# Recurrence and mixture of experts on one core: zeros in DRAM stored later, shared loads begun singly, and a loop of units written out

**Profiler page.** How to read it: one execution, slowest core, us unless ns; L and a number is a source line. 1 busy time by engine, 2 the same in 40 slices (tenths; PEclk the granted TensorE clock), 3 DMA queues, 4 the chain that set the end, 5 groups by cost and what they waited for, 6 DMA issues and landing times.

```text
span 3243.7 us, 200611 instructions
## 1 busy us (share of the span) xinstructions
PE 2992.2 (92%) x81456; PEld 2815.4 (87%) x81456; DVE 2007.1 (62%) x11277; ACT 1549.0 (48%) x11117; POOL 439.3 (14%) x443
## 2 busy tenths in 40 slices
PE   6798999999999999999999999999999999999876
PEld 6688889999899999899889889999999899999754
DVE  5566666666666666666666666666666666666432
ACT  5455555455454444454445445545444444454211
POOL 0000001111111111011111101111111111111232
PEclk6688889999999999999999999999999999999988
DMA  6743433333333333333333333333333333333300
GB/s 213 275 137 120 126 112 106 104 92 101 104 94 96 98 103 96 88 106 101 98 96 92 101 90 99 98 101 98 98 101 95 98 101 101 106 101 93 108 24 1
DMA packets 139632, 338.50 MB, mean 104 GB/s; under 512 B 25949, under 2 KB 25949, under 8 KB 138720
## 3 DMA queue, kind: packets, MB, share of 16 engines
q1 hardware_dynamic: 115456, 275.09, 28.9%
q0 software_dynamic: 23264, 50.52, 5.3%
HBM read 275.90 MB, written 60.63 MB: 104 GB/s over the span
## 4 chain that ended last, share of the span: by engine, by line
PE 81%; DVE 7%; issue 5%; ACT 4%; DMA 3%; SPq 0%; DVEq 0%; POOL 0%; POOLq 0%; another core or an unknown queue 0%; ACTq 0%
PE zb L841 23%; PE zb L849 23%; PE shared_up L947 11%; PE tile_up_and_down L996 7%; PE tile_up_and_down L1010 5%; PE shared_down L960 4%; PE inputs_and_routes L905 3%; ACT hp L1111 2%; DVE pre L1278 2%; DVE hp L1285 2%; PE inputs_and_routes L983 1%; PE inputs_and_routes L996 1%; DMA tile_room<-in_L_cond_w 1%; DVE tile_room L1424 1%; DVE acc L1407 1%
## 5 line engine op out<-in xcount | busy, mean ns | idle before, releaser
L1111 ACT ACTIVATE hp<-pre 128x4 f16<-128x4 f32 x4096 | 824.5, 201 | 1483.2 <-DVE pre L1278 1474.8
L841 PE MATMUL zb<-hp,wh 128*128 128x32 f16 x32768 | 1159.6, 177 | 120.3 <-ACT hp L1111 81.7
L841 PEld LDWEIGHTS zb<-hp,wh 128*128 128x128 f16 x32768 | 1040.7, 97 | 210.2 <-ACT hp L1111 139.4
L849 PE MATMUL zb<-hp,wh 128*128 128x32 f16 x32768 | 1185.7, 177 | 32.6 <-issue 25.7
L849 PEld LDWEIGHTS zb<-hp,wh 128*128 128x128 f16 x32768 | 1011.8, 96 | 41.9 <-issue 30.2
L1285 DVE TENSOR_TENSOR hp<-hist,hp 128x4 f16<-128x4 f32 x4096 | 668.1, 164 | 545.3 <-ACT hist L1113 466.4
L1278 DVE TENSOR_REDUCE pre<-zb 128x4 f32<-128x12 f32 x4096 | 681.0, 170 | 518.2 <-PE zb L849 416.9
L1113 ACT ACTIVATE hist<-pre 128x4 f32<-128x4 f32 x4096 | 788.4, 193 | 0.0
L947 PE MATMUL shared_up<-x1p,stream 128*128 128x128 f16 x6144 | 462.0, 222 | 12.7 <-DMA stream<-shared_up_parts 10.4
L947 PEld LDWEIGHTS shared_up<-x1p,stream 128*128 128x128 f16 x6144 | 361.4, 98 | 16.2 <-DMA stream<-shared_up_parts 11.6
L1123 ACT ACTIVATE zb<-xw 128x8 f32<-128x8 f32 x2048 | 342.0, 167 | 0.0
(11 more groups left out here) (132 smaller groups left out, 1928.0 us busy)
## 6 DMA issues: line engine op xcount, KB each, us to landing
stream<-shared_up_parts SPq DMA_DIRECT2D x256, 512.0 KB
stream<-shared_down_parts SPq DMA_DIRECT2D x256, 256.0 KB
xn<-in_x SPq DMA_DIRECT2D x64, 128.0 KB
x_rows_all<-tile_room SPq DMA_DIRECT2D x4, 2048.0 KB, 10.2
tile_room<-in_L_cond_W1e SPq DMA_DIRECT2D x16, 512.0 KB, 4.0
tile_room<-in_L_cond_W2e SPq DMA_DIRECT2D x16, 512.0 KB, 3.9
out<-tile_room SPq DMA_DIRECT2D x4, 2048.0 KB, 11.4
x_rows_all<-acc SPq DMA_DIRECT2D x64, 128.0 KB, 2.6
```

What stands on the lines that cost most here:

```text
L841: nc.tensor.matmul(zs[:, to, j, 0:REP * B], wpart(wh, 1, k, (H * to + j) * P, P), h[:, k:k + 1, 0, :, 0].to_broadcast([P, REP, B]), start= ...
L849: mm = nc.tensor.matmul(zs[:, to, j, B:B + REP * B], wpart(wh, 0, k, (H * to + j) * P, P), h[:, k:k + 1, :, :, 0].to_broadcast([P, REP // ...
L1111: nc.scalar.activation(hp[:, s % 2, k, 0, :, :], pre[:, k, :, :], ACT.Tanh, scale=1.0 / WS)\
```

**Starting point.**

| | before |
|---|---|
| time, median of 3 | 3225.65 us (3219.3 to 3228.06) |
| the profiled execution | 3245.62 us, span 3243.7 us |
| TensorE busy | 2992.2 us (92%), 81456 products |
| VectorE, ScalarE, GpSimd busy | 62%, 48%, 14% |
| mean granted TensorE clock | 0.951 of full speed |
| DMA | 338.50 MB, mean 104 GB/s |
| the chain that ended last | TensorE 81%, VectorE 7%, issue 5%, ScalarE 4%, DMA 3% |

**Task.**

```python
# x: (2, 2048, 512) f32.  Layer 0: a tanh recurrence over the 2048 positions
xw = x @ Wx + b                       # Wx, Wh: 512 x 512
h_t = tanh(xw_t + h_{t-1} @ Wh)       # h_0 = cond
x = x + h
# Layer 1: mixture of experts over the 4096 tokens
shared = (silu(x @ w1) * (x @ w3)) @ w2                 # 512 -> 1024 -> 512
s = sigmoid(concat([x, cond]) @ router_W)               # 8 experts
top 2 experts of s + router_bias; gates = s_sel / sum(s_sel)
routed = sum over the 2 of gate * (gelu(x @ W1e) @ W2e) # 512 -> 512 -> 512
x = x + (shared + routed) / 3
```

**Change tried.** The zeros are stored by `sp_unit` beside later weight loads, the x1 rows' from the 19th and the output rows' from the 28th load on, instead of around the first ones, and only the last 1792 of 2048 rows of each batch row; the waits for them move to unit 4 and to the first gather. An up part's load begins when its own slot is free, no longer with its neighbour's after the pair; the plan has each part's products (`SU`, now 8 of half the size) wait for a load task of 7 us. The loop of units 12 to 23 is written out in Python, so waits and addresses are constants.

```diff
--- before.py
+++ after.py
@@ -384,9 +384,13 @@
                     for i in range(JC):
                         task("act", ("xw", i), 0.29, ("XW lo", 0))
                 if self.s:
+                    for j in range(JS):
+                        if j >= 2:
+                            task("pool", ("load", j), 7.0, ("SU", j - 2))
+                        task("pe", ("SU", j), 0.0565, ("SU", j - 1) if j else ("x1 lo", 0, 1),
+                             ("silu", j // 2 - 1, 1) if j >= 2 else None, ("load", j) if j >= 2 else None, count=2 * KC * 3)
                     for i in range(JP):
-                        task("pe", ("SU", i), 0.0565, ("x1 lo", 0, 1), ("silu", i - 1, 1) if i else None, count=4 * KC * 3)
-                        task("act", ("tanh", i), 0.37, ("SU", i))
+                        task("act", ("tanh", i), 0.37, ("SU", 2 * i + 1))
                         halves("silu", i, 0.42, ("tanh", i), ("hid lo", i - 1) if i else None)
                         task("act", ("hid hi", i), 0.42, ("silu", i, 1))
                         task("dve", ("hid lo", i), 0.42, ("hid hi", i))
@@ -570,6 +574,11 @@
         def w0_slice(w, c, q=0):
             return w[:, q * PART + c * (PART // 2):q * PART + (c + 1) * (PART // 2)]
+
+
+        ZERO_FROM = NE - 1
+        ZERO_X, ZERO_OUT = (19, 21, 23, 25), (28, 31, 34, 37)
+
         CONSTS = 11 + 2 * E
@@ -589,8 +598,10 @@
         def zero_rows(sp, rows, i, signal):
-            n = NTOK // 4 // P
-            sp.dma_start(rows[i * n * P:(i + 1) * n * P, :].rearrange("(p r) c -> p r c", r=n),
+
+            b, n = i // 2, (T - ZERO_FROM * U) // 2 // P
+            start = b * T + ZERO_FROM * U + i % 2 * n * P
+            sp.dma_start(rows[start:start + n * P, :].rearrange("(p r) c -> p r c", r=n),
                          yt.rearrange("p (o c) -> p o c", o=1).to_broadcast([P, n, C])).then_inc(signal, 16)
         def parts_store(sp):
@@ -615,7 +626,7 @@
         def rows_store(sp, m):
             sp.wait_ge(acc_set, (m + 1).v())
-            if not m.above(0):
+            if m.above(ZERO_FROM - 1) and not m.above(ZERO_FROM):
                 sp.wait_ge(rows_zero, 64)
             for b in range(B):
                 sp.dma_start(xrows.rearrange("(b t) c -> b t c", b=B)[b, ds((m * U).v(), U), :],
@@ -636,9 +647,8 @@
                         continue
                     if what == "acc":
                         rows_store(sp, m)
-                    if what == "SU" and (k + 1 < JP or further):
-                        for j in range(2 * k + 2, 2 * k + 4):
-                            up_load(sp, m if k + 1 < JP else n, j % JS)
+                    if what == "SU" and (k + 2 < JS or further):
+                        up_load(sp, m if k + 2 < JS else n, (k + 2) % JS)
                     if what == "SD" and (k + 4 < JS or further):
                         down_load(sp, m if k + 4 < JS else n, (k + 4) % JS)
                     if what == "XT" and x_next:
@@ -647,8 +657,10 @@
                         base_store(sp, m)
                 if prep and n.v() * U + s in STAGED:
                     stage_load(sp, STAGED[n.v() * U + s])
-                    if STAGED[n.v() * U + s] in (14, 15, 16, 17):
-                        zero_rows(sp, out_rows, STAGED[n.v() * U + s] - 14, out_zero)
+                    if STAGED[n.v() * U + s] in ZERO_X:
+                        zero_rows(sp, xrows, ZERO_X.index(STAGED[n.v() * U + s]), rows_zero)
+                    if STAGED[n.v() * U + s] in ZERO_OUT:
+                        zero_rows(sp, out_rows, ZERO_OUT.index(STAGED[n.v() * U + s]), out_zero)
         @block.sync
         def _(sp):
@@ -672,8 +684,6 @@
               .then_inc(lists_set, 16)
             for g in range(SHARED_JOBS + 2):
                 stage_load(sp, g)
-                if g in (3, 5, 7, 9):
-                    zero_rows(sp, xrows, (g - 3) // 2, rows_zero)
             parts_store(sp)
             x_load(sp, Num(2))
             sp.wait_ge(parts_out[0], 16)
@@ -684,9 +694,8 @@
                 down_load(sp, Num(0), j)
             for n in range(2 * LOOP):
                 sp_unit(sp, Num(n), plan_of(n), True, n > 0, prep=True)
-            with sp.Fori(2, 4) as q:
-                for c in range(LOOP):
-                    sp_unit(sp, Num(c, q, LOOP), plan_of(2 * LOOP + c), True, True)
+            for n in range(2 * LOOP, 4 * LOOP):
+                sp_unit(sp, Num(n), plan_of(n), True, True)
             for n in range(4 * LOOP, NU):
                 sp_unit(sp, Num(n), plan_of(n), True, n + 2 < NU)
             sp_unit(sp, Num(NU), plan_of(NU, 2), False, False)
@@ -732,6 +741,7 @@
                 pool.wait_ge(xg_ps, (t - 1).v())
             else:
                 pool.wait_ge(w_split, S0 + 2 * JOBS)
+                pool.wait_ge(rows_zero, 64)
             nc.gpsimd.reg_add(rows_end, never, NTOK - 1)
             nc.gpsimd.indirect_dma_start(out=xg[:, t.mod(2), :], out_offset=None, in_=xrows,
                                          in_offset=bass.IndirectOffsetOnAxis(ap=mb[:, slot(t), 0:1], axis=0),
@@ -810,9 +820,8 @@
...
@@ -1039,7 +1048,8 @@
                     if what == "LOG":
                         pe_logits(pe, m, lo, hi)
                     if what == "SU":
-                        pe_ups(pe, m, k, lo, hi)
+                        o = k % 2 * 2 * KC * 3
+                        pe_ups(pe, m, k // 2, o + lo, o + hi)
                     if what == "SD":
                         pe_downs(pe, m, k, lo, hi)
                     if what == "RANK":
```

More of the change, by code:

```diff
@@ L812, in _ @@
                 pool_unit(pool, Num(n), plan_of(n))
-            with pool.Fori(2, 4) as q:
-                for c in range(LOOP):
-                    pool_unit(pool, Num(c, q, LOOP), plan_of(2 * LOOP + c))
+            for n in range(2 * LOOP, 4 * LOOP):
+                pool_unit(pool, Num(n), plan_of(n))
             for n in range(4 * LOOP, NU):
@@ L1070, in _ @@
                 pe_unit(pe, Num(n), plan_of(n))
-            with pe.Fori(2, 4) as q:
-                for c in range(LOOP):
-                    pe_unit(pe, Num(c, q, LOOP), plan_of(2 * LOOP + c))
+            for n in range(2 * LOOP, 4 * LOOP):
+                pe_unit(pe, Num(n), plan_of(n))
             for n in range(4 * LOOP, NU):
@@ L1258, in _ @@
                 act_unit(act, Num(n), plan_of(n), prep=True)
-            with act.Fori(2, 4) as q:
-                for c in range(LOOP):
-                    act_unit(act, Num(c, q, LOOP), plan_of(2 * LOOP + c))
+            for n in range(2 * LOOP, 4 * LOOP):
+                act_unit(act, Num(n), plan_of(n))
             for n in range(4 * LOOP, NU):
@@ L1516, in _ @@
                 dve_unit(dve, Num(n), plan_of(n), prep=True)
-            with dve.Fori(2, 4) as q:
-                for c in range(LOOP):
-                    dve_unit(dve, Num(c, q, LOOP), plan_of(2 * LOOP + c))
+            for n in range(2 * LOOP, 4 * LOOP):
+                dve_unit(dve, Num(n), plan_of(n))
             for n in range(4 * LOOP, NU):
```

**Effect.** The edit saved 1.2% of the run time.

| | before | after |
|---|---|---|
| time, median | 3223.61 us (3218.62 to 3228.06, 6 runs) | 3185.16 us (3178.72 to 3190.49, 6 runs) |
| ratio, 95% interval | | 0.9879 (0.9861 to 0.9897) |
| span of the profiled execution | 3243.7 us | 3181.4 us |

The change made the kernel faster by 38.5 us, 1.2%; a time of 3210 us had been forecast, a gain of 16 us by its sum. The measured median lies just inside the low end of the range (3183), but the size of the gain was missed by more than a factor of two.

The account below looks back on a forecast made before the run. The prediction took TensorE, through the recurrence's chain, to bound the kernel. Gains of 5 us (zeros), 7 us (loads) and 4 us (loop) summed to 16 us, so 3210 us, range 3183 to 3235.

Parts of the forecast that it names:

- What bounds the kernel: Whole kernel: TensorE through the recurrence's chain, busy 92% of the span; only shortening a step or a stall inside one helps.
- the clock of units 0 and 1 would stay: Start of the kernel: the low clock there follows from the light work of units 0 and 1 and stays.
- The loads: Shared up parts: begun one by one, the second half megabyte no longer waits with the first; 7 of 10.4 us gained.
- its fill should hardly move: Side-work plan: the new load tasks follow products that need about as long, so TensorE time per step hardly changes.
- The loop: Written out, 12 of 33 units lose register arithmetic; half of a 0.7% gap, 8 us of 1,100, counted as 4 us.
- The zeros: Start of the kernel: moving them can give back 8.6 us of TensorE issue stalls; 5 us counted.
- will bring some of it back: Later steps: zeros spread over them return some of the 8.6 us of issue stalls, leaving a gain of 5 us.
- The sum: Whole kernel: gains of 5 + 7 + 4 = 16 us, so 3210 us.
- The forecast way to the slower side: Added load tasks squeeze side work into fewer steps: 0.5 us per step, 2 steps, 31 units, 30 us; slower 0.17.

**Why the kernel became faster, and why the prediction was short.**

The main cause is the new plan of the shared up parts. With the plan and the single loads put in alone the kernel took 3220.47 us against 3243.23 (22.8 us less); with the plan alone and two loads still begun together it took 3216.93 us against 3243.96 (27.0 us less). Second comes the loop: written out alone, it gave 3230.42 us against 3243.23 (12.8 us less). The zeros work the other way: moved alone, they made it 3261.32 us (18.1 us more), and the whole change with its zeros back in their old places took 3198.98 us against 3208.91 with them moved. The whole change gained 35.1 us when it was timed again beside its parts (3208.91 against 3243.96) and 38.5 us in the first measurement.

- **What bounds the kernel: right.** The prediction said that only what shortens a step or a stall in one moves the end. TensorE's own work stayed the same in all kernels (4720 products in units 2 and 3); what changed is its idle time, and its granted clock in units 2 and 3 (0.85 before, 0.91 with the new plan). That the clock of units 0 and 1 would stay was right as well: 0.70 before, 0.72 after.
- **The loads: right in direction, mis-sized, and put down to the wrong half of the edit.** The prediction took the 10.4 us that TensorE waited for the parts and counted 7 us, chiefly because the second load no longer waits with the first. It measured 22.8 us, and the single loads give no gain that can be told apart from loads in pairs (ratios 0.9933 and 0.9912, with intervals that overlap). The failed step is "its fill should hardly move": the fill indeed did not move, but from that the prediction took the plan to be neutral. The plan's order moved: in unit 2 the third pair of parts now begins five steps after the second ends, in place of three, and the waits for parts, of which 7.5 us stood just there (step 27 of units 1, 2 and 3), went from 10.4 us to none. A wait also costs more than its length: behind the one in unit 3 TensorE ran 4 us at half clock, with 105 products where 122 are usual. Of the 22.8 us the waits are 10.4; the rest is partly that clock (TensorE's busy time in units 2 and 3 fell by 3.3 us), and for units 12 to 23, which had no such wait and still became 10.7 us shorter, it is the new order of the side work, since with loads still begun in pairs, where the plan is all that differs, they became 9.6 us shorter (1105.0 against 1114.6). Which move of the plan pays there was not tried.
- **The clock behind a wait.** This case shows half clock behind a stretch of 4 us with TensorE 31% busy. The Trainium skill, "TensorE: Matmul & The Clock Gate", section Part 1: The HAM clock gate, says that the default state is throttled and that activity releases it; by that rule an idle wait is followed by a stretch at 1.2 GHz, and the trace agrees (0.50 from 358 to 362 us, 0.92 in the 4 us after).
- **The loop: right in direction, mis-sized.** The prediction looked for register work, took half of a 0.7% gap between two windows and counted 4 us. It measured 12.8 us. The half that can be named is no register work but one pair of stalls of 3.85 + 2.65 us at the start of unit 18, where the loop goes back; it is in every looped trace and in no other. The prediction's search summed issue stalls and did not place them, so it never asked what the one at 1697 us stood at. The Trainium skill, "Runtime: NRT & Kernel Launch", section Instruction fetch mechanics, says that a taken branch whose target is not in the current window of code forces a fetch of the target before execution can go on, and that prefetch is otherwise sequential. The trace agrees: each of the two stalls ended about 1.5 us after a packet of 16 KB on the DMA queue of the instructions had landed, and so (0.8 to 1.6 us after one) did all 82 issue stalls of over 1.5 us between 100 and 2960 us in the nine traces. The cause of the other 6 us stays open. They have a place in the trace: shorter issue stalls in units 12 to 23 (17.9 us without the way back, 11.9 with the loop written out), and TensorE was also busy there for 11.0 us less with the same products, while units 6 to 11 and 24 to 31 took 8.4 us more in the same trace. A version with two loops of one round each took 3229.68 us and could have told the way back from the registers, but it lost the register work along with the way back (197070 instructions against 200611), so it can't.
- **The zeros: wrong in sign.** The prediction counted 5 us of gain from fewer issue stalls between 95 and 180 us. For that stretch it was right: with the whole change they fell from 8.6 to 4.7 us, and beside the new plan units 0 and 1 took 188.7 us with the zeros moved against 197.7 without. With the zeros moved alone these units gained only 2.4 us, as TensorE's waits for up parts rose there from 2.1 to 6.9 us. The failed step is the aside that zeros spread over later steps "will bring some of it back". They bring back more than all of it, 15.1 us in units 2 and 3 moved alone and 15.6 us in the whole change, since stores of 1.75 MB each there meet what TensorE waits for. With the zeros moved alone one such meeting held all engines for 7.73 us at 400 to 412 GB/s, and the whole kernel lost 18.1 us; over units 2 and 3 the waits for parts rose by 5.7 us and the issue stalls by 7.8 us. The new plan takes the waits for parts away, but the issue stalls came all the same (14.9 us against 2.5 without the moved zeros), the long ones behind code that landed late while the DMA engines were 61 to 105% busy. So units 2 and 3 lost as much as before the new plan, and the zeros cost 9.9 us in the whole change instead of 18.1 mainly because units 0 and 1 now gain 9.0 us. The Trainium skill, "DMA: Bandwidth & Descriptors", section Queues, rings and completion order, says that each DMA engine consumes the descriptors of one ring in ring order; the zeros and the loads are both issued by SyncE, and the trace shows TensorE waiting 7.73 us for the load that was issued 0.6 us behind the store.
- **The sum.** 5 + 7 + 4 = 16 us was forecast, 38.5 us measured. By parts it is -18.1 (zeros), +22.8 (plan and loads) and +12.8 (loop), which makes 17.5; that this near-agreement with the forecast is chance shows in its terms. The whole change, timed beside its parts, gained 35.1 us, so 17.6 us come from company: the zeros cost 8 us less beside the new plan, and plan and loop together gained 45.0 us (3198.98 against 3243.96) where alone they gave 22.8 and 12.8. That last surplus of 9 us is near the edge of the intervals (0.9858 up to 0.9877, the product of the two ratios is 0.9888) and was not explained.
- **The forecast way to the slower side** (side work pushed into fewer steps, 30 us) did not come: no unit's fill rose.

**What to carry to other kernels.**

In a kernel that a planner fills, a load belongs in the plan as a task with a duration: holding the consumer back by two steps took away waits for which making the loads finer was not needed. Price a stall of the engine that bounds the kernel at more than its length, for the half-clock stretch behind it (here 3.3 us more on 5.4 us of waits), and place each issue stall before summing them, since one at a loop's way back is a fixed cost that unrolling removes. Set long issue stalls against the packets of the instruction queue: code travels on the same DMA engines as the data. Bulk stores that nobody waits for are best left where the bounding engine waits neither for a load nor for code; moving them "later" was a loss here, as the later stretch streams its operands, so time such a part by itself.

**What the runs showed of the hardware that had not been expected.**

- A loop's way back held TensorE for 3.85 + 2.65 us, with 14 of the 16 products of the first group issued between the two halves, and much the same in all four traces with the loop (4.08 + 2.79 us with the zeros alone, 3.88 + 2.65 with the loads alone, 3.96 + 2.86 with the loads in pairs).
- All 82 issue stalls of TensorE of over 1.5 us (between 100 and 2960 us, nine traces) ended 0.8 to 1.6 us after a 16 KB packet of the instruction queue had landed. In the kernel before they were 10 stalls, 24.5 us in all.
- Behind 4 us with TensorE 31% busy the granted clock was 0.50 for 4 us, and the profile showed TensorE 100% busy there with 105 products where 122 are usual. A busy share alone hides such a stretch.
- The DMA engines' share stood at 1.03 to 1.04 with 400 to 412 GB/s while zeros and up parts were moved together.
- The kernel before took 3223.6 us in the first measurement and 3243.2 and 3244.0 us in the two later ones, 0.6% apart, while the ratio of the whole change came out as 0.9879 and 0.9884.
